# Transposes of h set between the two halves of the up product in a sorted mixture-of-experts loop

**Trace summary.** How to read it: one execution, slowest core, us unless ns; L and a number is a source line. 1 busy time by engine, 2 the same in 40 slices (tenths; PEclk the granted TensorE clock), 3 DMA queues, 4 the chain that set the end, 5 groups by cost and what they waited for, 6 DMA issues and landing times.

```text
span 1915.9 us, 33877 instructions
## 1 busy us (share of the span) xinstructions
PE 1823.6 (95%) x10024; PEld 1413.5 (74%) x10025; DVE 1267.4 (66%) x3640; ACT 781.4 (41%) x1579; POOL 463.7 (24%) x740
## 2 busy tenths in 40 slices
PE   8999999999989999659999999999999999999997
PEld 5566666577756666447888888888888888888886
DVE  5687777555422233477877787787778778777843
ACT  3676777532223333433333334333333433343321
POOL 2455555417734444100011001001100100110000
PEclk9999999999989999779999999999999999999999
DMA  9900000003323222512210220221022012202210
GB/s 357 225 17 1 0 0 1 1 12 105 119 83 93 94 93 91 192 44 83 86 60 33 89 83 17 78 88 69 20 88 83 27 67 89 80 8 73 69 48 11
DMA packets 92137, 137.90 MB, mean 72 GB/s; under 512 B 18564, under 2 KB 76164, under 8 KB 91524
## 3 DMA queue, kind: packets, MB, share of 16 engines
q1 hardware_dynamic: 85124, 117.83, 19.3%
q0 software_dynamic: 6912, 18.92, 2.8%
HBM read 98.51 MB, written 38.22 MB: 71 GB/s over the span
## 4 chain that ended last, share of the span: by engine, by line
PE 41%; issue 39%; DVE 9%; POOL 7%; ACT 2%; DMA 1%; DVEq 0%; POOLq 0%; ACTq 0%; SPq 0%
PE bank L610 6%; PE bank L184 5%; PE bank L631 4%; PE bank L1334 4%; PE bank L193 2%; POOL sorted_in L858 2%; PE bank L1292 2%; PE bank L1397 2%; PE bank L1340 2%; PE bank L1322 2%; PE bank L1425 1%; PE bank L621 1%; DMA sorted_in<-moe_pairs,moe_place 1%; PE bank L539 1%; PE bank L1404 1%
## 5 line engine op out<-in xcount | busy, mean ns | idle before, releaser
L184 PE MATMUL bank<-moe_xT,up_w 128*128 128x256 f32 x2304 | 545.7, 380 | 0.0
L184 PEld LDWEIGHTS bank<-moe_xT,up_w 128*128 128x128 f32 x2304 | 438.7, 190 | 60.0
L227 ACT ACTIVATE moe_silu<-bank 128x256 f32<-128x256 f32 x288 | 110.7, 384 | 574.2 <-PE bank L184 574.2
L193 PE MATMUL bank<-down_w,moe_hT 128*128 128x256 f32 x1152 | 303.9, 387 | 5.6 <-DVE moe_hT L294 2.8
L193 PEld LDWEIGHTS bank<-down_w,moe_hT 128*128 128x128 f32 x1152 | 207.1, 190 | 39.1 <-DVE moe_hT L294 7.9
L1588 DVE TENSOR_REDUCE tops<-bank 128x4 f32<-128x1024 f32 (+1 forms) x96 | 117.5, 1224 | 57.1 <-PE bank L1334 55.0
L1487 ACT ACTIVATE probs<-bank 128x1024 f32<-128x1024 f32 x96 | 98.7, 1028 | 82.6 <-PE bank L1340 82.6
L326 POOL TENSOR_TENSOR moe_prstd<-moe_pmv,minus_half 128x2 f32<-128x2 f32 x16 | 12.1, 759 | 453.8 <-DVE moe_pmv L304 453.8
L830 DVE TENSOR_TENSOR moe_h<-moe_silu,bank 128x176 f32<-128x176 f32 x80 | 27.0, 337 | 140.5 <-ACT moe_silu L681 140.5
L610 PE MATMUL bank<-up_w,moe_xT 128*128 x320 | 116.8, 488 | 0.7 <-ACT moe_xT L676 0.6
L294 DVE TENSOR_TENSOR moe_hT<-moe_silu,bank 128x256 f32<-128x256 f32 x256 | 107.7, 421 | 8.8
(11 more groups left out here) (314 smaller groups left out, 3319.9 us busy)
## 6 DMA issues: line engine op xcount, KB each, us to landing
up_w<-comb_rows SPq DMA_DIRECT2D x32, 768.0 KB, 5.3
m<-decay_rows SPq DMA_DIRECT2D x16, 1024.0 KB, 5.0
comb_got<-results SPq DMA_DIRECT2D x16, 768.0 KB, 7.7
moe_rows<-sorted_in SPq DMA_DIRECT2D x80, 128.5 KB, 2.0
sorted_in<-zero SPq DMA_DIRECT2D x10, 1024.0 KB, 9.6
down_w<-comb_rows SPq DMA_DIRECT2D x16, 512.0 KB, 8.4
up_w<-in_up SPq DMA_DIRECT2D x2, 3168.0 KB, 16.3
up_w<-in_up SPq DMA_DIRECT2D x2, 2304.0 KB, 11.9
```

The source lines that it names most:

```text
L184: last = mm(k.bank[:, UP_BANK + i % 3, half * S:(half + 1) * S], m.w_up[:, c, at + half * m.inter:at + (half + 1) * m.inter], m.xT[:, par, ...
L193: last = mm(k.bank[:, SUM_BANK, j * D:(j + 1) * D], m.hT[:, i % 3, j * P:(j + 1) * P], m.w_down[:, m.expert(i), :], start=(i == 0 and j == ...
L227: nc.scalar.activation(m.silu[:, i % 3, :], k.bank[:, UP_BANK + i % 3, 0:S], ACT.Silu).then_inc(m.silu_ready, 1)
```

**Old kernel.**

| what | value |
|---|---|
| time, median of 3 runs (lowest to highest) | 1915.67 us (1914.83 to 1921.57) |
| span of the profiled execution | 1915.9 us |
| TensorE (PE) busy | 1823.6 us, 95% |
| VectorE (DVE) busy | 1267.4 us, 66% |
| ScalarE (ACT) busy | 781.4 us, 41% |
| up product of the sorted blocks, PE, line 610 | 116.8 us |
| down product of the sorted blocks, PE, line 631 | 85.1 us |
| first and last start of a record of line 610 | 539.3 and 764.5 us |

**Computes.**

```python
def _swiglu(t, wa, wb, wo):
    h = jax.nn.silu(t @ wa.T) * (t @ wb.T)
    return h @ wo.T
t = x.reshape(-1, DIM)                                   # 4096 x 256
scores = jax.nn.softmax(t @ gate_w.T, axis=-1)
weights, indices = jax.lax.top_k(scores, TOP_K)          # 2 of 16
y = jnp.zeros_like(t)
for e in range(N_EXPERTS):
    w_e = jnp.sum(jnp.where(indices == e, weights, 0.0), axis=-1)
    y = y + _swiglu(t, w1[e], w3[e], w2[e]) * w_e[:, None]   # INTER = 176
z = _swiglu(t, sw1, sw3, sw2)
return (y + z).reshape(shape)
```

**Modification.** The up product is cut into its two matmuls. The first (contraction rows 0 to 127, which starts the accumulation) becomes a step of its own, `up_first`, and stands behind the down product; the second (rows 128 to 255, which ends it) stays where the whole product was. The transposes of h stand between them. The waits of the up product, for its transposed rows and for its bank, go with the first half. No other engine has a step for `up_first`, so their orders are as before.

```diff
@@ block_tile
     if not first:
         yield "down", b - 1, (row - 1) % ROWS
+    if not last:
+        yield "up_first", b + 1, (row + 1) % ROWS
     yield "turn", b, row
     if not last:
         yield "up", b + 1, (row + 1) % ROWS
@@ SparseMoe.__init__
-        self.blocks = Steps(SLOTS, block_tile, ("fetch0", "fetch1", "turn_x", "up"), ("down",), 4, ROWS)
+        self.blocks = Steps(SLOTS, block_tile, ("fetch0", "fetch1", "turn_x", "up_first", "up"), ("down",), 4, ROWS)
@@ sparse_tensor
-        if what == "up":
+        if what == "up_first":
             expert = expert_of(b, 1)
             pe.wait_ge(m.xT_ready, EARLY + b + 1)
             if begun(b - 1):
                 pe.wait_ge(m.h_ready, m.ups + b - 1)
-            for c in range(KD):
-                last = nc.tensor.matmul(k.bank[:, 2 + par, 0:2 * inter], m.xT[:, par, c, :],
-                                        cols(m.w_up[:, c, :], expert, 2 * inter), start=(c == 0), stop=(c == KD - 1))
-            last.then_inc(m.up_full, 1)
+            nc.tensor.matmul(k.bank[:, 2 + par, 0:2 * inter], m.xT[:, par, 0, :],
+                             cols(m.w_up[:, 0, :], expert, 2 * inter), start=True, stop=False)
+        if what == "up":
+            expert = expert_of(b, 1)
+            nc.tensor.matmul(k.bank[:, 2 + par, 0:2 * inter], m.xT[:, par, 1, :],
+                             cols(m.w_up[:, 1, :], expert, 2 * inter), start=False, stop=True).then_inc(m.up_full, 1)
             if begun(b):
                 expert_of(b - 1, 0)
             place[0] += 1
```

**After the run.** New time over old: 1.0105, so slower.

The changed kernel takes 1938.07 us (median of 6 runs, 1931.42 to 1940.53), against 1918.62 us of the kernel before (6 runs, 1914.83 to 1923.92). The ratio is 1.0105, 95% interval 1.0086 to 1.0124: slower by about 1%. The profiled execution spans 1938.8 us.

The account below looks back on a forecast made before the run. The prediction took TensorE's four products to bound the loop, so only short stalls could come back: about half of the 8.8 us wait for h, 4.5 us, giving 1911 us, range 1903 to 1920 us.

Parts of the forecast that it names:

- TensorE sets the pace of the loop, and no matmul is added: Loop of sorted blocks: the chain of waits is nearly all TensorE's four products; the change can only bring back short stalls.
- The wait for h goes, 8.8 us in all, and about half of it comes back: Transposes of h: some 36 steps in 200 us wait for VectorE's h, 8.8 us together; about 4.5 us comes back.
- The first half waits for ScalarE's copy of the transposed rows, which costs the other half: First half of the up product: its operand, ScalarE's copy, comes only 0.11 us earlier than h, the one it replaces.
- The copy of the transposed h comes later, but still has the second half of the up product and the next transposes to hide behind: Ahead of the down product: the later copy of transposed h was claimed to stay hidden; no size given.
- The issue wait ahead of the transposes, 6.6 us in 18 steps, stays: Behind the down product: the "issue" wait, 6.6 us over 18 steps, stays, now ahead of the up product's first half.
- The way to slower: the first half needs the expert's number at once, 15 us: Load behind the down product: if all 80 steps show half of 0.37 us, 15 us more, 1930 us; slower's chance 0.11.

**Why the prediction was wrong.**

The forecast was 1911 us, range 1903 to 1920 us, and 0.69 for no change within 0.5%; measured were 1938.07 us against 1918.62 us, 1.05% slower.

The main cause: the split puts the transposes of h 0.6 us later, so ScalarE's copy of the transposed h ends only 0.14 us before the down product that needs it, instead of 0.78 us. TensorE takes its instructions in order, and behind that down product stands the load of the next expert's number, which with its register instructions takes about 0.75 us of the instruction stream. Held at the wait for the copy, the stream reaches the load too late: in all of 66 steps it begins behind the down product's first weight load, by 0.3 us, where in the kernel before it began ahead of that in half of the steps, by 0.4 us. All that stands behind it is late with it, and the weight load of the first half of the up product waits 0.52 us in every step. In the first of the four steps of a pass the copy is 0.6 us early, and it is a further load ahead of the down product that holds the stream. In the chain of products a step loses 0.36 us by it; as other waits went, the loop is 18.4 us longer in 80 steps, 0.23 us a step. Three runs show it. With the load taken ahead of that wait, nothing else changed, the kernel took 1.0016 of the time before; with it behind the wait but still ahead of the down product, 1.0198. And with the wait taken away by giving the down product an older block's h, the load left in place, 0.9985.

Point by point:

- *TensorE sets the pace of the loop, and no matmul is added.* Held. The loop's 18.4 us more are stalls ahead of and within the same products.
- *The wait for h goes, 8.8 us in all, and about half of it comes back.* The wait went entirely, but the changed kernel gains nothing by it. With the down product given an older block's h the loop was 6.3 us shorter than before; that run leaves out a wait that the kernel needs, and half of its steps still stall, so how much of the 8.8 us can be had is not shown.
- *The first half waits for ScalarE's copy of the transposed rows, which costs the other half.* This was not what bound. The copy ends 0.64 us before the first half starts, and with the first half given the rows of the block before, which lie ready, the kernel still took 1.0053.
- *The copy of the transposed h comes later, but still has the second half of the up product and the next transposes to hide behind.* Here the prediction failed. The sentence nearly holds for the down product itself, which starts with nothing ahead of it and takes 0.94 us in the chain against 0.86 us before. It left out that the same wait holds the instruction stream, and with it the load behind the down product: 0.52 us of waiting in each step.
- *The issue wait ahead of the transposes, 6.6 us in 18 steps, stays.* It grew to 34.0 us in 66 steps. It was read as a cost of one step in four; the load is there in every step, and in the kernel before it began ahead of the down product in half of them (36 of 72), and was hidden there.
- *The way to slower: the first half needs the expert's number at once, 15 us.* The right instruction and about the right size, 18.4 us, given 0.11. The reason was only half right: a first half at a fixed address, which needs no number, was still held up 0.42 us a step, and with the down product's wait gone the load stands just as close to its use and costs nothing in half the steps.

Taking away the first half's wait for the rows, or its use of the register, gave back about 0.1 us a step each (1.0053 and 1.0065). In either run one short instruction less stands between the load and the first half's weight load, and these stand about 0.1 us apart in the trace. What stays open is what a kernel with right results and an early load in every step would take: the run with the load ahead of the wait still leaves TensorE about 0.8 us idle in the first step of each pass of four blocks.

**What to carry to other kernels.**

A wait on an in-order engine delays not only the instruction it guards but all that stands behind it, also what needs nothing from it. So before moving work, look at how much earlier than its use each operand lands, and at what short register loads, waits and address computations stand behind that wait and live in its slack. A register load belongs ahead of the wait that comes late, and two of them in a row can be too many: here one alone stayed hidden there, and two left the engine 0.82 us idle.

**What the runs showed of the hardware.**

- The load of one number into a register of TensorE cost 0.75 us of its instruction stream, 0.89 us from operand to weight load against 0.14 us without it. The load's own record is 0.30 us (120 loads, 0.296 us at the least). Two in a row ahead of a down product left TensorE 0.82 us idle.
- The chain and the waits don't name this load: there it is "issue", and a longer piece of the product behind it (0.85 us for a half that takes 0.59 us otherwise). Asked for by its line, the trace has it as TENSOR_LOAD, with its start. The stall made TensorE look busier, 1841.8 us against 1823.6 us.
- Short register and semaphore instructions of TensorE take 0.03 to 0.05 us each by their records, but behind the load they start about 0.1 us apart.
- In the old order, moving that load over two short transposes, and so behind their wait for h, cost 45.9 us in 80 steps, 0.57 us a step.
